# A graph network kernel: chunk fields and row stores moved, 178 gathers a layer for 180, the decoder's stages split

## What was changed

- The fields of the gathered tiles' chunks (`chunk_fields`) and the transposes to columns (`idxT`, `dstT`) move from between batches 0 to 3 to unit 0, behind pieces 1 and 3. The first row products start behind batch 3 in place of 4, the scales (`powers`) are made behind batch 1. Two of the edge one-hots move from pieces 2 and 4 to 5 and 6.
- The stores of the first rows move from ScalarE's queue to SyncE's, ahead of the counts' first store.
- The last gathered tile has 16 chunks in place of 18: 178 a layer.
- In the decoder, `dec2` is split into `dec2` and `dec2n` (normalisation), `x1T` into `x1r` (rows) and `x1T` (transposes). For strip 4, whose late stages share unit 0 with strip 6, the normalisation stands behind the sums of strip 6, the transposes behind its gates.
- In the first mean layer, `hid` and `y` of strip 6 stand one piece earlier.

```diff
-FIELDS2, MIDS, POWERS, COLUMNS2, M0_AT, M0_LAG, M0_KEPT = 0, 1, 2, 2, 4, 2, 5
+MIDS, POWERS, M0_AT, M0_LAG = 2, 1, 3, 2
+FIELDS2, COLUMNS2 = (0, 1), (0, 3)
...
+CHUNKS = GT * NCH - 2
+CHUNK_ROWS = (TPS * NCH, CHUNKS - TPS * NCH)
...
-                        5: at(4, sums=0) + at(5, dec1=0, dec2=1) + at(4, gates0=2, gates1=3) + at(5, x1T=4) + at(4, dec1=5, dec2=6),
-                        0: at(6, sums=0) + at(4, x1T=1) + at(6, gates0=1, gates1=2, dec1=3, dec2=4, x1T=6)})
+                        5: at(4, sums=0) + at(5, dec1=0, dec2=1, dec2n=1) + at(4, gates0=2, gates1=3) + at(5, x1r=4, x1T=4) + at(4, dec1=5, dec2=6),
+                        0: at(6, sums=0) + at(4, dec2n=0, x1r=1) + at(6, gates0=1, gates1=2) + at(4, x1T=3) + at(6, dec1=3, dec2=4, dec2n=4, x1r=6, x1T=6)})
...
-                       5: at(4, sums=0, hid=1, y=3), 0: at(6, sums=0, hid=1, y=2)})
+                       5: at(4, sums=0, hid=1, y=3), 0: at(6, sums=0, hid=0, y=1)})
...
-    clock, begun, issued, used, plan = 0.0, 20.0 if layer == 0 else None, [], [], {}
+    clock, begun, issued, used, plan = 0.0, 24.0 if layer == 0 else None, [], [], {}
...
+            for t in range(STRIPS):
+                of = m_rows[0][:, t * TPS:(t + 1) * TPS, :, :].rearrange("p t h f -> p t (h f)")
+                to = rows_d[0][row_tiles(t), :].rearrange("(t p) x -> p t x", p=P)
+                sp.wait_ge(s["m0_lo"], t + 1)
+                sp.dma_start(to, of).then_inc(s["rows_out"], 16)
             half_store(0)
             hot_keep(0)
...
@@ gathers @@
-                for i in range(GT * NCH):
-                    n = layer * GT * NCH + i
+                for i in range(CHUNKS):
+                    n = layer * CHUNKS + i
...
@@ scalar @@
-                if n >= M0_AT + M0_KEPT:
-                    rows_store(n - M0_AT - M0_KEPT + 1, n - M0_AT - M0_KEPT, 0)
-                if n == COLUMNS2:
-                    act.wait_ge(s["cols2_ps"], 1)
-                    act.activation(dstT[:, :], banks[:, 7, 0:GT * NCH], ACT.Copy).then_inc(s["idx_set"], 1)
-            for t in range(BUILT[0] - M0_AT - M0_KEPT, STRIPS):
-                rows_store(t + 1, t, 0)
...
                 if stage == "dec2":
                     act.wait_ge(s["o_set"], i + 1)
                     act.activation(x1_s, x1_s, ACT.Sigmoid).then_inc(s["sig_set"], 1)
+                if stage == "dec2n":
                     deviation(i)
-                if stage == "x1T":
+                if stage == "x1r":
                     high(q, layer, strip, s["x1_set"], i + 1, x1_s, X1_SCALE)
...
+                if stage == "x1T":
                     act.wait_ge(s["x1T_ps_set"], i + 1)
...
@@ vector @@
-                if n == FIELDS2:
-                    chunk_fields()
-                if n == COLUMNS2 + 1:
-                    dve.wait_ge(s["cols2_ps"], 1)
-                    dve.tensor_copy(idxT[:, :], banks[:, 6, 0:GT * NCH]).then_inc(s["idx_set"], 1)
...
                     clear_rows()
+                if stage == "dec2n":
                     dve.wait_ge(s["sig_set"], i + 1)
...
-                if stage == "x1T":
+                if stage == "x1r":
                     low(q, layer, strip, x1_s, X1_SCALE)
...
-                    if u == 0 and c in (2, 4):
-                        edge_onehot(c // 2 - 1)
+                    if (u, c) == FIELDS2:
+                        chunk_fields()
...
+                    if (u, c) == COLUMNS2:
+                        dve.wait_ge(s["cols2_ps"], 1)
+                        dve.tensor_copy(idxT[:, 0:CHUNKS], banks[:, 6, 0:CHUNKS]).then_inc(s["idx_set"], 1)
+                        dve.wait_ge(s["idx_set"], 2)
+                        clear_rows()
+                    if u == 0 and c > 4:
+                        edge_onehot(c - 5)
```

More of the change, by code:

```diff
@@ L102 @@
     "gru": {n: at(n - 1, sums=0, gates0=0, gates1=1, rows=4) for n in range(1, 4)},
-    "decode": {n: at(n - 1, sums=0, gates0=0, gates1=1, dec1=3, dec2=4, x1T=6) for n in range(1, 4)},
+    "decode": {n: at(n - 1, sums=0, gates0=0, gates1=1, dec1=3, dec2=4, dec2n=4, x1r=6, x1T=6) for n in range(1, 4)},
     "mean1": {n: at(n - 1, sums=0, hid=1, y=3) for n in range(1, 4)},
@@ L108 @@
                      5: at(4, sums=0, gates0=0, gates1=1, rows=4), 0: at(6, sums=0, gates0=0, gates1=1, rows=2)})
-PLANS["decode"].update({4: at(3, sums=0, gates0=0, gates1=1, dec1=2, dec2=2, x1T=4) + at(5, sums=4, gates0=5, gates1=6),
-                        5: at(4, sums=0) + at(5, dec1=0, dec2=1) + at(4, gates0=2, gates1=3) + at(5, x1T=4) + at(4, dec1=5, dec2=6),
-                        0: at(6, sums=0) + at(4, x1T=1) + at(6, gates0=1, gates1=2, dec1=3, dec2=4, x1T=6)})
+PLANS["decode"].update({4: at(3, sums=0, gates0=0, gates1=1, dec1=2, dec2=2, dec2n=2, x1r=4, x1T=4) + at(5, sums=4, gates0=5, gates1=6),
+                        5: at(4, sums=0) + at(5, dec1=0, dec2=1, dec2n=1) + at(4, gates0=2, gates1=3) + at(5, x1r=4, x1T=4) + at(4, dec1=5, dec2=6),
+                        0: at(6, sums=0) + at(4, dec2n=0, x1r=1) + at(6, gates0=1, gates1=2) + at(4, x1T=3) + at(6, dec1=3, dec2=4, dec2n=4, x1r=6, x1T=6)})
 PLANS["mean1"].update({4: at(3, sums=0, hid=1, y=2) + at(5, sums=3, hid=4, y=5),
-                       5: at(4, sums=0, hid=1, y=3), 0: at(6, sums=0, hid=1, y=2)})
+                       5: at(4, sums=0, hid=1, y=3), 0: at(6, sums=0, hid=0, y=1)})
 PLANS["mean2"].update({4: at(3, sums=0, mean=1) + at(5, sums=3, mean=4), 5: at(4, sums=0, mean=2)})
@@ L150, in gather_plan @@
             chunks = []
-            while begun is not None and len(used) < GT * NCH:
+            while begun is not None and len(used) < CHUNKS:
                 i = len(used)
@@ L179, in tile_ends, with used_by @@
     before, after = due(layer, n, c)
-    return [i // NCH for i in before + after if i % NCH == NCH - 1]
+    return [i // NCH for i in before + after if i % NCH == NCH - 1 or i == CHUNKS - 1]
+def used_by(layer, j):
+    return layer * CHUNKS + min((j + 1) * NCH, CHUNKS)
 class Steps:
@@ L467, in tiles_kept @@
                     if 0 < to < 7:
-                        hot_load(to, tile, (layer * GT + j + 1) * NCH)
+                        hot_load(to, tile, used_by(layer, j))
+            for t in range(STRIPS):
[3 more added lines that the diff above has]
+                sp.dma_start(to, of).then_inc(s["rows_out"], 16)
             half_store(0)
@@ L524, in _ @@
             pool.wait_ge(s["pad_out"], 16)
-            for i, r in enumerate((TPS * NCH, (GT - TPS) * NCH)):
+            for i, r in enumerate(CHUNK_ROWS):
                 pool.indirect_dma_start(near2[0:r, i * P:(i + 1) * P], None, keys_d.rearrange("(a b) -> a b", b=1),
@@ L595, in rows_store @@
             def rows_store(count, strip, layer):
-                act.wait_ge(s["m0_lo"] if layer == 0 else s["lo_set"], count)
+                act.wait_ge(s["lo_set"], count)
                 of = m_rows[layer % 2][:, strip * TPS:(strip + 1) * TPS, :, :].rearrange("p t h f -> p t (h f)")
@@ L628, in tiles_out @@
                         continue
-                    act.wait_ge(s["edge_used"], (layer * GT + j + 1) * NCH)
+                    act.wait_ge(s["edge_used"], used_by(layer, j))
                     if 0 < layer < 6:
@@ L784, in _ @@
                                 evict(batch)
+                        if layer == 0 and (n, c) == COLUMNS2:
+                            act.wait_ge(s["cols2_ps"], 1)
+                            act.activation(dstT[:, 0:CHUNKS], banks[:, 7, 0:CHUNKS], ACT.Copy).then_inc(s["idx_set"], 1)
                     if layer == 4 and n == 0:
@@ L1034, in edge_onehot @@
                     dve.wait_ge(edge_hot_out[j % 2], 16 * (j // 2))
-                dve.tensor_tensor(edge_hot[:, j % 2, :].rearrange("p (k d) -> p k d", d=P),
-                                  dstT[:, j * NCH:(j + 1) * NCH].unsqueeze(2).broadcast_to((P, NCH, P)),
-                                  iota_h[:, :, 0].unsqueeze(1).broadcast_to((P, NCH, P)), ALU.is_equal).then_inc(s["edge_set"], 1)
+                m = min(NCH, CHUNKS - j * NCH)
+                dve.tensor_tensor(edge_hot[:, j % 2, 0:m * P].rearrange("p (k d) -> p k d", d=P),
+                                  dstT[:, j * NCH:j * NCH + m].unsqueeze(2).broadcast_to((P, m, P)),
+                                  iota_h[:, :, 0].unsqueeze(1).broadcast_to((P, m, P)), ALU.is_equal).then_inc(s["edge_set"], 1)
             def clear_rows():
@@ L1043, in _ @@
                 m0_low(t)
-            dve.wait_ge(s["m0_lo"], STRIPS)
-            clear_rows()
             counted = work[0:WROWS, 0, 0:PWIN * P // 2].bitcast(f16).rearrange("p (g j) -> p g j", j=P)
@@ L1431, in m0 @@
                 if t == 0:
-                    pe.wait_ge(s["idx_set"], 2)
                     pe.wait_ge(s["scales_set"], 1)
@@ L1444, in _ @@
                     m0(n - M0_AT)
[L1445 to L1452, removed]
             pe.wait_ge(s["parts_lo"], 2)
@@ L1544, in gathered @@
                 j, k = divmod(i, NCH)
```

(13 more changed lines are left out.)

## The program it belongs to

```python
h = relu(x @ enc_w1.T + enc_b1) @ enc_w2.T + enc_b2
for w in conv_w:                       # 5 steps
    m = h @ w
    agg = segment_sum(m[src], dst)     # 100,000 edges
    h = GRU(agg, h)
h = relu(h)
x = layernorm(x + sigmoid(relu(h @ dec_w1.T + dec_b1) @ dec_w2.T + dec_b2))

def layer(h, W, b):
    mean = segment_sum(h[src], dst) / max(count, 1)
    return relu((h + mean) @ W + b)
z = layer(layer(x, W1, b1), W2, b2)    # hidden width 256, out 128
out = layernorm(x + z)
```

## The kernel as it stood

| | before |
|---|---|
| time of the runs, median | 2248.8 us |
| profiled execution: time, span | 2249.61 us, 2248.0 us |
| TensorE matmuls busy | 2115.8 us (94%) |
| VectorE, ScalarE, GpSimd busy | 841.2, 505.2, 1329.0 us |
| mean granted TensorE clock | 0.976 |
| indirect DMAs of row chunks | 1260, starts from 112.5 to 2224.6 us |
| two products of a chunk (L1558, L1559), busy in all | 170.4 and 170.5 us |

### Profiler output for the unedited kernel

How to read it: one execution, slowest core, us unless ns; L and a number is a source line. 1 busy time by engine, 2 the same in 40 slices (tenths; PEclk the granted TensorE clock), 3 DMA queues, 4 the chain that set the end, 5 groups by cost and what they waited for, 6 DMA issues and landing times.

```text
span 2248.0 us, 33511 instructions
## 1 busy us (share of the span) xinstructions
PE 2115.8 (94%) x13610; PEld 1326.1 (59%) x13610; DVE 841.2 (37%) x1638; ACT 505.2 (22%) x639; POOL 1329.0 (59%) x1285
## 2 busy tenths in 40 slices
PE   5699999999999999999999999999989999799994
PEld 2566666666666566666666665666655555455552
DVE  6787877543334322233122332333442101102133
ACT  4455655411112111122111221222321001000000
POOL 2077775037776177770777716777303777647774
PEclk8799999999999999999999999999999999899997
DMA  4354455365555555545556455665545665667763
GB/s 131 109 161 143 135 172 153 94 218 177 173 184 135 179 187 180 188 126 175 181 184 191 137 175 164 201 187 164 147 151 173 217 218 168 199 206 237 247 203 75
DMA packets 208285, 384.70 MB, mean 171 GB/s; under 512 B 33071, under 2 KB 146093, under 8 KB 207998
## 3 DMA queue, kind: packets, MB, share of 16 engines
q1 hardware_dynamic: 103606, 250.13, 33.9%
q0 software_dynamic: 41040, 84.20, 14.2%
q10 hardware_dynamic: 63480, 48.15, 6.9%
HBM read 314.93 MB, written 67.44 MB: 170 GB/s over the span
## 4 chain that ended last, share of the span: by engine, by line
PE 79%; DVE 7%; POOL 5%; issue 3%; DMA 3%; ACT 1%; ACTq 0%; POOLq 0%; DVEq 0%
PE banks L1458 49%; PE banks L1481 7%; POOL scratch L539 5%; PE banks L1565 4%; PE banks L1566 4%; PE banks L1567 4%; PE banks L1558 3%; PE banks L1559 3%; PE banks L1425 2%; PE banks L1598 2%; DMA scratch<-m_rows,idxT 2%; DVE arena L959 1%; PE banks L1648 1%; PE banks L1641 1%; DVE scratch L1035 1%
## 5 line engine op out<-in xcount | busy, mean ns | idle before, releaser
L539 POOL DMA_INDIRECT scratch<-m_rows,idxT x1260 | 1311.7, 1041 | 857.9 <-issue 470.5
L1458 PE MATMUL banks<-ring,arena 128*128 128x448 fp8e3 (+1 forms) x3234 | 639.9, 356 | 8.0 <-DVE gate_in L1111 8.0
L1458 PE MATMUL banks<-ring,parts 128*128 128x448 fp8e3 (+1 forms) x3234 | 640.4, 356 | 2.4 <-ACT arena L740 2.1
L1458 PEld LDWEIGHTS banks<-ring,arena 128*128 128x128 f16 x3234 | 312.0, 98 | 303.0 <-issue 20.8
L1458 PEld LDWEIGHTS banks<-ring,parts 128*128 128x128 f16 x3234 | 312.3, 98 | 296.8 <-issue 14.9
L1481 PE MATMUL banks<-ring,parts 128*128 128x448 fp8e3 (+1 forms) x1078 | 234.3, 357 | 2.1 <-DVE parts L1011 2.1
L1558 PE MATMUL banks<-scratch 128*128 128x128 fp8e3 x1260 | 170.4, 221 | 33.5 <-DMA scratch<-m_rows,idxT 32.2
L593 ACT ACTIVATE ring<-banks 128x1000 int16<-128x1000 f32 x132 | 167.3, 1304 | 84.3 <-PE banks L1425 66.4
L1559 PE MATMUL banks<-scratch 128*128 128x128 fp8e3 x1260 | 170.5, 221 | 0.0
L638 ACT ACTIVATE arena<-banks,c_gate 128x448 f32<-128x448 f32 x70 | 44.3, 633 | 533.2 <-PE banks L1567 533.2
L1558 PEld LDWEIGHTS banks<-scratch 128*128 128x128 f16 x1260 | 123.1, 98 | 57.0 <-DMA scratch<-m_rows,idxT 36.9
(11 more groups left out here) (234 smaller groups left out, 1920.9 us busy)
## 6 DMA issues: line engine op xcount, KB each, us to landing
ring<-pair_counts SPq DMA_DIRECT2D x120, 896.0 KB, 4.7
ring<-pair_counts SPq DMA_DIRECT2D x90, 672.0 KB, 4.3
pair_counts<-ring SPq DMA_DIRECT2D x10, 2800.0 KB, 11.1
scratch<-m_rows,idxT POOLq DMA_INDIRECT x1260
scratch<-edge_hot SPq DMA_DIRECT2D x60, 288.0 KB, 5.2
m_rows<-parts ACTq DMA_DIRECT2D x28, 448.0 KB
ring<-pair_counts SPq DMA_DIRECT2D x24, 512.0 KB, 4.5
m_rows<-arena ACTq DMA_DIRECT2D x21, 448.0 KB
```

The source lines that it names most:

```text
L539: pool.indirect_dma_start(edge_rows[:, n % SLOTS, :], None, rows_d[layer % 2], bass.IndirectOffsetOnAxis(ap=idxT[:, i:i + 1], axis=0), bou ...
L1458: return pe.matmul(psA[:, b, 0:width], m_rows[layer % 2][:, t, part, :], pair[:, b * H:b * H + width, r], start=t == part == 0, stop=t == ...
```

## Measured

Faster: a run takes 1.1% less time than it did.

The kernel takes 2223.5 us (median of 4 runs, 2221.87 to 2226.47) against 2248.6 us before: a ratio of 0.989, 95% interval 0.9873 to 0.9907, or 25.1 us less. The profiled execution has a span of 2221.7 us against 2248.0.

What follows compares the result with a forecast made beforehand. TensorE, busy 94% of the span, was taken as the bound except where layers 5 and 6 end with gathers. Terms 8 + 2 + 7 + 2.6 + 6.1 gave about 26 us, taken as 24: 2225 us, range 2215 to 2237.

Steps and rivals of the forecast that it cites:

- Only waits can be won: Whole kernel: TensorE is busy 94% of the span, so only its waits can be won.
- Head, 8 us: Before and in the first unit: moved chunk fields, earlier row products and stores off ScalarE's queue save 8 us.
- Chunks: Layers 0 to 4: fourteen fewer chunks, at most 0.27 us of TensorE each, save 2 us.
- Decoder, 7 us: Decoder: strip 6's sums before strip 4's normalisation, and transposes behind both gates, save 7 us and start gathers as much earlier.
- Layers 5 and 6 end with their gathers: Layers 5 and 6: gathers set both ends; two fewer give 2.6 us each, an earlier start in layer 6 3.5.
- The second rows, 3.5 us: Layer 6: strip 6's rows come one chunk of dense work earlier, less some 2 us waiting for means: 3.5 us.
- Overlap, 2 us taken off: Whole sum: some of the about 26 us will overlap, so 24 us is taken.
- The way to slower: Row stores: seven at 4.5 us hold SyncE 31 us, delaying counts' stores and evictions: 2254 us; chance of slower 0.03.

## Looking back

### Why the prediction was right in the sum and wrong in one term

The main cause: 25.1 us came off (2248.6 to 2223.5 us) because the last two layers end with their gathers, and the gathers of both start earlier and are fewer. Of the 26.3 us of the span, 17.2 stand at the first gather of layer 5 (1716.51 to 1699.30 us), won ahead of it, and 9.1 behind it. That a later start of the gathers alone lengthens the kernel was shown by itself: with the store of strip 6's rows held back, so that layer 5's gathers began 14.8 us behind the end of the unit ahead of them in place of 0.2 us ahead of it, and nothing else changed, the kernel took 2238.1 us, 14.6 more. In its trace 11.8 us of the 15.0 us of delay reached the end; another 2.5 us were lost ahead of the held store's effect, in slower products of TensorE above all. Undone one at a time, the parts are worth (the last column sets each kernel against the kernel before as timed beside it, 2248.3 to 2250.6 us, and the changed kernel against its 2248.6):

| part | forecast, us | undone alone, us longer | the same against the kernel before |
|---|---|---|---|
| head: chunk fields, row products, row stores | 8 | 4.4 | 2.5 |
| 178 gathers for 180 | 7.2 (2 + 2.6 + 2.6) | 8.0 | 8.3 |
| the decoder's order | 7 | 8.4 | 8.7 |
| the second rows of strip 6, one piece earlier | 3.5 | 4.1 | 3.5 |
| sum | 25.7, taken as 24 | 24.9 | 23.0 |

- **Only waits can be won.** Largely right: TensorE's busy time fell by 6.0 of the 26.3 us of the span.
- **Head, 8 us.** This step failed in its size. The forecast removed 4.5 us of chunk fields and one batch ahead of the first row products, and they did come 6.0 us sooner (74.85 to 68.81 us). It removed ScalarE's stand of 11.35 us behind its own store queue, and that is gone. The displaced chunk fields, for which it took back 1 us, now make TensorE wait 2.84 us in the first unit (104.01 us). The first sums were 7.5 us ahead, about as forecast. What failed is the step from there to the end: the forecast let the lead stand, and at the sums of strip 1 it was 4.1 us, at the end of layer 0 3.7. In the changed kernel an edge one-hot of 2.5 us now stands on VectorE at 157.96 us, ahead of a piece's batches; TensorE waits for one of them, and runs the next 8 products in 3.01 us where 1.68 is the rule:

```profile
161.92 0.65 PE L1437 MATMUL banks<-arena 128*128 128x125 f16 x8 [2.10 <-DVE arena L969]
162.64 3.01 PE L1484 MATMUL banks<-ring,parts 128*128 128x448 fp8e3 x8
```

  These two make 3.4 of the 3.9 us by which that unit is longer than before. But the place of the one-hot is not the root: with the plan moved so that it stood elsewhere, TensorE waited 2.36 us for gathers one unit earlier and ended layer 0 at the same 454.1 us. In both, the first gather starts where it did before the change (112.48 us then, 112.32 and 113.54 us now). Before, it waited for the first row stores to land; now these have landed by 102 us (from 102 to 112 us the DMA engines move nothing), and it waits for the index columns, which come behind piece 3 of the first unit. GpSimd before and in the changed kernel:

```profile
112.48 1.49 POOL L539 DMA_INDIRECT scratch<-m_rows,idxT  x1 [57.15 <-DMA m_rows<-parts]
```

```profile
112.32 1.58 POOL L551 DMA_INDIRECT scratch<-m_rows,idxT  x1 [56.92 <-DVE idxT L1349]
```

  That this later place of the columns eats the lead is argued, not shown; an earlier place was not tried.
- **Chunks.** Right in mechanism, a little small: 8.0 us for 7.2. Putting back two chunks a layer lengthened the gathers of layer 5 by 2.5 us and of layer 6 by 2.2.
- **Decoder, 7 us.** Right in mechanism, 1.4 us small. The forecast named the wait of 8.00 us, the slow 32 products behind it, and the wait of 1.21 us for the transposed rows. The first fell to 2.96 us, as the sums of strip 6 still take VectorE about 2.8 us. The last was mis-sized: with the sums first but the transposes still ahead of the gates, the gates waited 3.78 us for them and the kernel took 4.3 us longer. The shorter wait had made the next one longer, and only the transposes behind the gates took it away.
- **Layers 5 and 6 end with their gathers.** Right, and what carried the sum. GpSimd issues a gather in 1.0 us and the next 0.3 us later: 177 steps in 233.0 us in layer 5, 236.2 in layer 6. At the end of the two layers TensorE waits 7.0 and 9.6 us for the last of them (9.7 and 15.3 us before), so its own work ends that much ahead of theirs. The Trainium skill, Perfetto Trace Analysis, section "DMA Instruction — SWDGE (GPSIMD)", says that such an instruction's recorded end is the end of making descriptors and not of the transfer; the trace agrees, for TensorE takes the last chunks of layer 5 at 1939.56 us, 7.3 us after the last gather's start. One has to add that landing to the issue chain. Before the change the last chunks were taken 4.6 us after the last gather's start (1958.02 us), so 2.6 us of the lead were lost in the landing; why it takes longer in one execution than in another stays open.
- **The second rows, 3.5 us.** Right: 4.1 us between the means and the next gathers, from the kernel before to the changed one (26.4 to 22.3 us); with this alone undone the stretch was 25.2 us, 2.9 us more. TensorE pays for it with a wait of 3.3 us for the means, larger than the 2 us forecast, and it cost nothing further, since the gathers rule there.
- **Overlap, 2 us taken off.** Not settled: undone one at a time, the four parts sum to 24.9 or to 23.0 of the 25.1 us, by what they are set against.
- **The way to slower** did not come about. The forecast priced each of the seven row stores at 4.5 us of SyncE, 31 us in all; that was the slowest of the seven issues on ScalarE's queue (4.58 us, the median 1.13). On SyncE an issue took 0.36 to 0.39 us. The 14.45 us of the timeline (74.21 to 88.66 us) are mostly SyncE waiting for VectorE to finish each strip's rows, and the counts' first store followed at 88.73 us (92.64 before), with no eviction behind it late.

### What to carry to other kernels

When a layer ends with a serial chain on another engine (here 178 gathers at 1.3 us), count its start and its number, not the busy engine's waits alone: of a later start by 15.0 us, 11.8 us came out at the end here. Where stages of two strips share a unit, put first what the next matmul waits for, and look at the wait that stands behind the one you remove; it can grow. A lead won at the head of a kernel can be lost where the transfers that feed it do not start earlier too; here that is argued, and only the loss of 3.8 of 7.5 us is measured.

### What the runs showed of the hardware

- **The same wait, two clocks.** Behind the same wait of 2.96 us the same 32 products took 6.21 us in five of the profiled kernels of this change, 7.89 us in one and 9.14 and 9.16 us in two. Over 1647.5 to 1699.3 us the granted clock was 1.00, full speed, in the changed kernel, and in the slower one with the rows held a little it was 0.94 over the like stretch and 0.67 over the 32 products, a mean of the two levels of 1.2 and 2.4 GHz. The Trainium skill, TensorE: Matmul & The Clock Gate, section "What's actually happening", says of a kernel's start that the number of matmuls at the lower clock differs between runs of one kernel; these traces show the like in mid-kernel, with 2.9 us of difference at one place that is alike in all eight. The runs of one kernel here spread by 0.5 to 6 us; that this is a reason for it is likely, not shown, as each kernel has one trace.
- **Issues in a burst hold their engine.** Before the change ScalarE issued seven row stores of 448 KB within 15 us, the last four of them in 11.54 us (one took 4.58 us), and its next activation stood 11.35 us idle behind them. Its 42 later row stores, each by itself, took 0.37 to 0.38 us, and the seven from SyncE in the changed kernel 0.36 to 0.39 us; these came 1.6 to 3.1 us apart. Whether the spacing or what else the queues carried made the difference was not tested.
- **The landing of a gather varies.** In the ten traces TensorE's last wait for a gather of layer 5 ended 4.0 to 7.8 us after the last gather's start, in layer 6 4.0 to 5.4 us. At the end of a chain that alone can move the end by 3.8 us.
